# Expert logits and softmax of a soft mixture of experts in two halves of the experts, with far sums, gates and output-bias matmuls moved into the first group

**Profile.** The page is one execution under the profiler, slowest core; times in us unless marked ns, Lnnn a source line. Parts: engine busy times, 40 slices in busy tenths (PEclk is TensorE's granted clock), DMA queues, the critical chain, the costliest instruction groups (busy, mean ns, idle before and its releaser), DMA issues.

```text
span 371.0 us, 7443 instructions
## 1 busy us (share of the span) xinstructions
PE 346.3 (93%) x2468; PEld 322.2 (87%) x2468; DVE 277.0 (75%) x454; ACT 243.8 (66%) x519; POOL 53.6 (14%) x84
## 2 busy tenths in 40 slices
PE   6299999974999999999999999999999999999993
PEld 6288776654899999999999999999999999999992
DVE  0123367898588897898988788888988987898841
ACT  1212456546688768787878787687878787877830
POOL 3012003104003203110320022032003201200000
PEclk9758599998999999999999999999999999999996
DMA  6998000000027465546546664555466366546112
GB/s 192 245 276 216 0 0 2 2 0 0 2 81 207 113 199 151 162 139 171 180 120 204 170 188 124 181 150 158 150 171 192 107 207 186 175 129 167 33 27 64
DMA packets 25839, 48.60 MB, mean 131 GB/s; under 512 B 3136, under 2 KB 14944, under 8 KB 25824
## 3 DMA queue, kind: packets, MB, share of 16 engines
q1 hardware_dynamic: 25824, 48.40, 45.5%
HBM read 41.71 MB, written 0.39 MB: 113 GB/s over the span
## 4 chain that ended last, share of the span: by engine, by line
PE 87%; DMA 4%; DVE 4%; SPq 2%; ACT 2%; issue 0%; DVEq 0%
PE EO L864 20%; PE EO L865 9%; PE R L821 8%; PE R L848 7%; PE R L849 6%; PE R L850 6%; PE R L853 6%; PE R L852 6%; PE Y L878 4%; PE R L714 3%; DMA pe_exp<-xT_dram 2%; PE R L741 2%; DMA eog<-eot 2%; PE R L740 2%; DVE pe_exp L579 1%; PE R L910 1%
## 5 line engine op out<-in xcount | busy, mean ns | idle before, releaser
L864 PE MATMUL EO<-w2s,hh 128*128 128x384 f32 x384 | 114.1, 361 | 0.0
L865 PE MATMUL EO<-w2s,hl 128*128 128x192 f32 x384 | 96.1, 250 | 0.0
L356 ACT ACTIVATE hf<-R,rawA 128x256 f32<-128x256 f32 x192 | 77.5, 467 | 13.4 <-PE R L853 13.0
L864 PEld LDWEIGHTS EO<-w2s,hh 128*128 128x128 f32 x384 | 72.3, 188 | 1.9 <-issue 1.9
L865 PEld LDWEIGHTS EO<-w2s,hl 128*128 128x128 f32 x384 | 73.4, 191 | 0.0
L505 DVE TENSOR_TENSOR hl<-hf,hh 128x512 fp32r<-128x512 f32 x96 | 63.5, 690 | 4.1
L848 PE MATMUL R<-xABh,w1h 128*128 128x256 f32 x192 | 55.6, 290 | 1.0 <-DVE xCl L521 1.0
L849 PE MATMUL R<-xABl,w1h 128*128 128x256 f32 x192 | 54.3, 283 | 0.0
L850 PE MATMUL R<-xABh,w1l 128*128 128x256 f32 x192 | 54.3, 283 | 0.0
L852 PE MATMUL R<-xCh,w1c 128*128 128x256 f32 x192 | 54.3, 283 | 0.0
L853 PE MATMUL R<-xCl,w1c 128*128 128x256 f32 x192 | 54.2, 283 | 0.0
(11 more groups left out here) (160 smaller groups left out, 529.2 us busy)
## 6 DMA issues: line engine op xcount, KB each, us to landing
rawA<-wA_dram SPq DMA_DIRECT2D x32, 579.0 KB, 5.3
rawA<-wA_dram SPq DMA_DIRECT2D x32, 384.0 KB, 3.5
rawC<-wC_dram SPq DMA_DIRECT2D x32, 192.0 KB, 4.2
eog<-eot SPq DMA_DIRECT2D x64, 96.0 KB, 2.9
pe_exp<-xT_dram SPq DMA_DIRECT2D x4, 384.0 KB, 9.1
eog<-wtokT_dram SPq DMA_DIRECT2D x1, 576.0 KB, 3.6
phA<-phi_dram SPq DMA_DIRECT2D x1, 512.0 KB, 7.9
wat<-wattnAB_dram SPq DMA_DIRECT2D x1, 384.0 KB, 8.9
```

Source lines behind the costliest of these rows:

```text
L356: g = nc.scalar.activation(hf[:, at:at + ROWS], R[:, k, m * ROWS:(m + 1) * ROWS], ACT.Gelu, bias=rawA[:, slot, H + HT * D + t:H + HT * D + ...
L864: mm(EO[:, r, 0:2 * D], hh[:, par, t, rows], w2s[:, par, t, :], start=(t == 0), stop=False)
L865: x = mm(EO[:, r, 0:D], hl[:, par, t, rows], w2s[:, par, t, 0:D], start=False, stop=(t == HT - 1))
```

**Old kernel.**

| What | Value |
|---|---|
| Time, median of 3 executions | 365.53 us (365.52 to 365.99) |
| Span of the profiled execution | 371.0 us (its own time outside the profiler is not recorded apart from the three above) |
| PE / DVE / ACT / POOL busy | 93% / 75% / 66% / 14% |
| Chain that ended last: PE, DVE, ACT | 87%, 4%, 2% |
| First DVE pass over logits (L578) starts | 67.60 us |
| PE busy from 95 to 150 us, granted clock | all of it, 1.00 |
| One f1 (30 matmuls, 0.12 us apart on the chain) | 3.6 us, the first one 3.85 us |
| Both halves of f2 of expert 0, on the chain | 102.58 to 105.97 us |
| Output-bias matmuls (L893) | 97.22 us, 1.56 us |
| DVE from uE (L631) to the instruction behind gates | 88.23 to 89.49 us |

**Task.**

```python
# h: tokens (8 x 64, 192 features) after the patch embedding and attention
E, S, H = (32, 32, 768); D = 192
xn   = _l2norm(x, axis=2)                       # x is the layer-normed h
phin = scale * _l2norm(phi, axis=0)
logits = jnp.einsum('bld,des->bles', xn, phin)
d_w = softmax(logits, axis=-1)                  # over the 32 slots of an expert
c_w = softmax(logits.reshape(b, l, E * S), -1)  # over all 1024 slots
slots = jnp.einsum('bld,bles->besd', xn, d_w)
h1 = gelu(jnp.einsum('besd,edh->besh', slots, w1) + b1[:, None, :])
eo = jnp.einsum('besh,ehd->besd', h1, w2) + b2[:, None, :]
return jnp.einsum('bkd,blk->bld', eo.reshape(b, E * S, d), c_w)
```

**Modification.** Logits, maximum, difference, exponential and sum of a tile are done for experts 0 to 15 (the near half) and 16 to 31 (the far half) apart, each in one bank. The near halves of all tiles stand before the far halves on TensorE; on VectorE and ScalarE near and far stages interleave by their turn times. The far sums and the gates stand behind the first h_split on VectorE, outside the turns. The gate transposes stand between the two halves of the first f2, in the fourth bank of R, with their copy on ScalarE there too, and the output-bias matmuls stand behind the first half of expert 1's f2. GpSimd waits for the gates inside its first group.

```diff
--- before.py
+++ after.py
@@ -191,9 +191,17 @@
 
             return x[:, :, :].rearrange("p e (s b) -> p (e s) b", b=B)[:, :, 4 * half:4 * half + 4]
 
-        def logit_banks(t):
-
-            return EO[:, :, :] if t == 2 else Y[:, :, :]
+        def logit_bank(t):
+
+            return (EO if t >= 2 else Y)[:, t % 2, :]
+
+        def half_cols(a):
+
+            return slice(512 * a, 512 * a + 512)
+
+        def half_experts(a):
+
+            return slice(E // 2 * a, E // 2 * a + E // 2)
 
         def turns(*stages):
 
@@ -294,12 +302,13 @@
 
             turns((pow1, (8.7, 13.5, 17.8, 22.6)), (phi_pow, (20.9,)), (pow2, (33.4, 37.0, 39.1, 44.5)),
                   (phi_lo, (34.0,)), (first_dwn, (46.0, 53.7, 57.7, 59.4)))
-            pool.wait_ge(gate_up, 1)
 
             def body(j, first, last):
                 for i in range(2):
                     if i == 0:
 
+                        if first:
+                            pool.wait_ge(gate_up, 1)
                         wait(pool, cwT_mm, j)
                         for t in range(NT):
                             x = weights(cws, j, t, gexp)
@@ -419,10 +428,17 @@
                 nc.scalar.activation(phAh, phA[:, :], ACT.Copy)
                 nc.scalar.activation(phCs[0:DC, :], phC[:, :], ACT.Copy).then_inc(phh_up, 1)
 
-            def logits(t):
-
-                act.wait_ge(lgm_up, t + 1)
-                nc.scalar.activation(pe_exp[:, t, :], pe_exp[:, t, :], ACT.Exp).then_inc(lge_up, 1)
+            def half_exp(t, a):
+
+                act.wait_ge(lgm_up, NT * a + t + 1)
+                nc.scalar.activation(pe_exp[:, t, half_cols(a)], pe_exp[:, t, half_cols(a)], ACT.Exp).then_inc(lge_up, 1)
+
+            def near_exp(t):
+                half_exp(t, 0)
+
+            def far_exp(t):
+
+                half_exp(t, 1)
                 act.wait_ge(nM_up, t + 1)
                 nc.scalar.activation(tE[:, t, :], mE[:, t, :], ACT.Exp, bias=nM[:, t:t + 1]).then_inc(tE_up, 1)
 
@@ -433,12 +449,11 @@
                   (values, (21.7, 26.9, 34.7, 36.7)), (exps, (21.9, 25.8, 32.2, 37.3)), (phi_hi, (30.2,)),
                   (pT, (26.8, 32.1, 34.6, 40.2)), (yT, (28.6, 33.2, 36.1, 41.3)),
                   (xnT, (36.4, 40.9, 43.9, 47.1)), (spread, (34.9, 44.3, 45.6, 58.3)),
-                  (logits, (42.8, 49.2, 52.1, 56.2)), (slots_hi_first, (57.3, 61.9)),
-                  (lambda _: nc.scalar.preload_act_table(ACT.Gelu), (56.300000000000004,)),
+                  (near_exp, (42.8, 49.2, 52.1, 54.2)), (slots_hi_first, (57.3, 61.9)),
+                  (far_exp, (55.0, 56.0, 58.0, 59.0)),
+                  (lambda _: nc.scalar.preload_act_table(ACT.Gelu), (59.1,)),
                   (lambda _: w1_split(0, 0, 0, 0), (20.1,)), (lambda _: w1_split(1, 1, 1, 0), (24.3,)),
                   (lambda _: w2_split(0, 0, 0, 0), (47.4,)))
-            act.wait_ge(gT_mm, NT)
-            nc.scalar.activation(gateT[:, :], EO[0:E, 0, :], ACT.Copy).then_inc(gT_up, 1)
             gelu(0, 0, 0, 0)
 
             def body(j, first, last):
@@ -460,6 +475,9 @@
                         wait(act, eo_add, e * 2 + (r - 1))
                         nc.scalar.activation(eol[:, r, :], EO[:, r, D:2 * D], ACT.Copy).then_inc(eo_cp, 1)
                         if r == 0:
+                            if first and i == 0:
+                                act.wait_ge(gT_mm, NT)
+                                nc.scalar.activation(gateT[:, :], R[0:E, G, :], ACT.Copy).then_inc(gT_up, 1)
                             if i == 1:
                                 act.wait_ge(cwT_mm, j + 1)
                                 wait(act, comb, j)
@@ -566,25 +584,34 @@
                 nc.vector.tensor_scalar(xn[:, t, :], h[:, t, :], mv[:, t, 0:1], pwr[:, t:t + 1], ALU.subtract,
                                         ALU.mult).then_inc(xn2_up, 1)
 
-            def bc(x):
-                return x.unsqueeze(2).broadcast_to([P, E, S])
-
-
-            def less_max(t):
-                lg = logit_banks(t).rearrange("p a (e s) -> p (a e) s", s=S)
-                if t == 0:
+
+            def less_max(t, a):
+                lg = logit_bank(t).rearrange("p (e s) -> p e s", s=S)
+                if t == 0 and a == 0:
                     dve.wait_ge(tok_mm, NT)
-                dve.wait_ge(lg_mm, t + 1)
-                link(nc.vector.tensor_reduce(mE[:, t, :], lg, AX.X, ALU.max))
-                nc.vector.tensor_tensor(pe_exp[:, t, :].rearrange("p (e s) -> p e s", s=S), lg, bc(mE[:, t, :]),
+                dve.wait_ge(lg_mm, NT * a + t + 1)
+                link(nc.vector.tensor_reduce(mE[:, t, half_experts(a)], lg, AX.X, ALU.max))
+                nc.vector.tensor_tensor(pe_exp[:, t, half_cols(a)].rearrange("p (e s) -> p e s", s=S), lg,
+                                        mE[:, t, half_experts(a)].unsqueeze(2).broadcast_to([P, E // 2, S]),
                                         ALU.subtract).then_inc(lgm_up, 1)
+
+            def sums(t, a):
+                dve.wait_ge(lge_up, NT * a + t + 1)
+                link(nc.vector.tensor_reduce(sE[:, t, half_experts(a)],
+                                             pe_exp[:, t, half_cols(a)].rearrange("p (e s) -> p e s", s=S), AX.X,
+                                             ALU.add))
+                nc.vector.reciprocal(rE[:, t, half_experts(a)], sE[:, t, half_experts(a)]).then_inc(rE_up, 1)
+
+            def near_max(t):
+                less_max(t, 0)
+
+            def near_sums(t):
+                sums(t, 0)
+
+            def far_max(t):
+
+                less_max(t, 1)
                 nc.vector.tensor_reduce(nM[:, t:t + 1], mE[:, t, :], AX.X, ALU.max, negate=True).then_inc(nM_up, 1)
-
-            def sums(t):
-                dve.wait_ge(lge_up, t + 1)
-                link(nc.vector.tensor_reduce(sE[:, t, :], pe_exp[:, t, :].rearrange("p (e s) -> p e s", s=S), AX.X,
-                                             ALU.add))
-                nc.vector.reciprocal(rE[:, t, :], sE[:, t, :]).then_inc(rE_up, 1)
 
             def phi_square_sum(_):
 
@@ -627,7 +654,7 @@
             def gates(_):
 
                 dve.wait_ge(tE_up, NT)
-                dve.wait_ge(rE_up, NT)
+                dve.wait_ge(rE_up, 2 * NT)
                 link(nc.vector.tensor_tensor(uE[:, :, :], sE[:, :, :], tE[:, :, :], ALU.mult))
                 link(nc.vector.tensor_reduce(uS[:, :], uE[:, :, :], AX.X, ALU.add))
                 link(nc.vector.reciprocal(ru[:, :], uS[:, :]))
@@ -643,10 +670,14 @@
                   (phi_scale, (27.7,)), (score_max, (16.3, 24.9, 31.7, 36.8)),
                   (probs, (25.1, 27.3, 33.3, 39.0)), (phi_lo, (34.4,)), (residual, (32.0, 35.6, 37.7, 43.0)),
                   (norm2, (34.1, 39.4, 39.8, 45.9)), (xnT_lo, (37.1, 42.6, 46.2, 49.1)),
-                  (less_max, (40.1, 46.6, 49.5, 53.5)), (sums, (44.3, 52.0, 56.0, 57.7)), (gates, (60.5,)),
+                  (near_max, (40.1, 46.6, 49.5, 51.0)), (near_sums, (44.3, 50.0, 52.0, 54.5)),
+                  (far_max, (54.0, 55.0, 56.0, 57.0)),
                   (slots_lo_first, (59.3, 63.1)), (lambda _: w1_split(0, 0, 0, 0), (25.6,)),
                   (lambda _: w1_split(1, 1, 1, 0), (30.0,)), (lambda _: w2_split(0, 0, 0, 0), (61.6,)))
             h_split(0, 0)
+            for t in range(NT):
+                sums(t, 1)
+            gates(0)
 
             def body(j, first, last):
                 for i in range(EG):
@@ -785,26 +816,30 @@
                 mm(R[DC:P, t, 3 * P:4 * P], xn[:, t, P:D], ident[:, :], start=True, stop=True)
                 transposes(R[:, t, 2 * P:4 * P], xn, t, t2_mm)
 
-            def logits(t):
+            def logits(t, a):
 
                 c = slice(P * t, P * t + P)
-                if t == 0:
-                    pe.wait_ge(phlA_up, 1)
-                    pe.wait_ge(phlC_up, 1)
-                pe.wait_ge(xnT_up, t + 1)
-                if t == 2:
-                    pe.wait_ge(v_up, NT)
+                if a == 1:
+                    pe.wait_ge(lgm_up, t + 1)
                 else:
-                    wait(pe, lgm_up, min(t, 2))
-                for a in range(2):
-                    bank = logit_banks(t)[:, a, :]
-                    n = slice(512 * a, 512 * a + 512)
-                    mm(bank, uABh[:, c], phAh[:, n], start=True, stop=False)
-                    mm(bank, uABh[:, c], phAl[:, n], start=False, stop=False)
-                    mm(bank, uABl[:, c], phAh[:, n], start=False, stop=False)
-                    mm(bank, uCh[:, c], phCs[:, n], start=False, stop=False)
-                    x = mm(bank, uCl[:, c], phCs[:, n], start=False, stop=True)
-                x.then_inc(lg_mm, 1)
+                    if t == 0:
+                        pe.wait_ge(phlA_up, 1)
+                        pe.wait_ge(phlC_up, 1)
+                    pe.wait_ge(xnT_up, t + 1)
+                    if t == 2:
+                        pe.wait_ge(v_up, NT)
+                bank, n = logit_bank(t), half_cols(a)
```

(39 more changed lines are left out.)

**Forecast.** TensorE, never idle once the expert groups run, was taken to set the time, with VectorE setting the order before. Loss 3.4 minus gain 1.8 gave 1.6, rounded down to 1.4 us longer: 366.9 us, range 365.0 to 368.6.

**After the run.** Slower: a run takes 1.3% more time than it did.

The changed kernel is slower. Its executions took 369.95 to 387.29 us (median 379.18 of 5), those of the kernel before 365.52 to 366.82 us (median 365.99 of 5). The ratio is 1.0134, 95% interval 1.0072 to 1.0195: about 4.9 us. So it is read by distances inside the stages, not by its span.

A forecast was written before the change was run, and what follows sets the result against it.

The forecast's parts named there:

- the mechanism of the loss: Behind expert 0's first layer: VectorE's far sums and gates come late, so TensorE stalls and expert 1's weights are delayed; 3.4 us.
- The gain in front: Ahead of expert 0's first layer: halved stages let it start near 91.65 us instead of 93.45; 1.8 us gained.
- VectorE's third difference of the far half: Ahead of tile 3's copies: at about 84.3 us it holds up ScalarE's far exponential; copies end at 86.6 instead of 88.4.
- The stall at the gate transposes: In expert 0's group: TensorE arrives at +9.15 us, the gates end at +11.3, so it stalls 2.2 us.
- The transposes' own 0.6 us on TensorE's path: Gate transposes in expert 0's group: 0.60 us, hidden in a wait before, now lie on TensorE's path.
- the loss in the first group: From expert 0's first layer on: gate stall 2.2 us, transposes 0.60 and VectorE's lag 0.6, together 3.4 us lost.
- VectorE's lag behind the gates: In expert 1: late VectorE work delays the weights of its second layer by a further 0.6 us.
- The strongest way to the other side: Between the slots' halves: less idle TensorE keeps full clock, gain about 3.4 us, time 365.5 us; chances faster 0.15, same 0.22.

**Why the prediction was right and wrong.**

The forecast was 1.4 us slower (366.9 us, range 365.0 to 368.6); measured were about 4.9 us (ratio 1.0134, and 1.0127 when repeated). The direction and the mechanism of the loss were right, its size was not.

**The main cause** is where the four far sums (the sums over experts 16 to 31) stand. Behind the split of expert 0's hidden values into high and low parts (the hidden split), VectorE has little slack, and its delay passes to TensorE, which sets the time. From the start of expert 0's first layer to the slots of group 1 on TensorE, the kernel before took 25.1 us and the changed one 31.3. With the far sums alone put back ahead of the split this stretch took 27.6 us, and the kernel's ratio to the one before fell from 1.0127 to 1.0005 (interval 0.9966 to 1.0043). The kernel before, with gates, transposes and biases moved as in the change but its logits whole, took 26.0 us there, and 30.0 once four sums that nothing uses stood behind the split.

**The gain in front** was forecast at 1.8 us, from counting VectorE's passes through the halved stages. It measured 2.15: the last residual addition of the attention block (tile 3, on VectorE) 1.0 us earlier, and the way from it to expert 0's first layer 21.2 us instead of 22.35. The number was right, the reason only in part. The copies that the second half of the slots waits for ended 15.95 us behind that residual instead of 17.30. VectorE's last difference that ScalarE waited for ahead of them came only 0.23 us sooner; the string of ScalarE's work from there to the end of the copies shrank from 4.58 to 3.46 us, because the load of the Gelu table, 1.28 us at 85.10 us in the kernel before, now stands behind the copies. The forecast didn't name that move, and put the copies behind VectorE's third difference of the far half (experts 16 to 31); in the trace ScalarE worked without a pause from the second one on (93.24 to 96.70 us). So that the gain came out near 1.8 us is in part luck. No run moved the load alone; its share is read from the trace.

**The stall at the gate transposes** was forecast at 2.2 us, from gates that end 11.3 us and a TensorE that arrives 9.15 us behind the first layer's start. It measured 2.33 us. Both moments came later, by nearly the same: TensorE arrived at 10.9 us and the transposes started at 13.2 us, since the first layer ran partly at half clock and the hidden split behind it ended at 8.2 us instead of 6.5. The transposes' own 0.6 us on TensorE's path came as forecast (0.61 us).

**The step that failed is the sum of the loss in the first group, 3.4 us; it measured 6.2.** One term was missing and one too small.

- The first layer of expert 0 was taken at full clock, because it was so before. In both traces of the changed kernel it ran mostly at the 1.2 GHz level (in the first, granted clock 0.51 from 97 to 106 us). Its second layer started 9.03 us behind the start of the first, against 8.97 us before with 1.50 us of bias matmuls in between: 1.56 us lost that the forecast didn't have.
- VectorE's lag behind the gates, forecast at 0.6 us, measured 1.4. In the changed kernel's trace, behind the transposes' end at 115.75 us, half a second layer and one first layer (5.3 us before) would have brought TensorE to expert 1's second layer at 121.1 us; it started at 122.5. A half clock of 3.4 us covers it in that trace. In the changed kernel with 14 added matmuls ahead of the second half of the slots, the clock stayed full there, the same time was a wait of 1.4 us for VectorE, and the whole stretch took 31.1 us. So the half clock behind the stall is not a cost of its own.

1.56 + 2.33 + 0.6 + 1.4 = 5.9 of the 6.2 us. The same two terms hold what the forecast lacked: 1.56 + 0.8 of the 2.8 us.

**The strongest way to the other side** was that less idle time between the halves of the slots would keep the clock full, which would bring the gain in front to about 3.4 us. In two traces the second half of the slots did run at full clock (2.05 us instead of 3.6 to 3.8): in the changed kernel with 14 matmuls of ones in that gap, and in the one with far sums and gates both ahead of the hidden split, whose gap was empty. The front then gained 3.3 us (1.0, and 20.1 us instead of 22.35 from the last residual), as forecast for that case. But in both the clock then fell in the first layer. So the clock isn't won by filling that gap. The Trainium skill, "TensorE: Matmul & The Clock Gate", section "What's actually happening", says that the gate's timing is not tied to the kernel's start, so that the moment of a clock change differs from run to run, by 500 ns to either side. The moments differ here too, but by far more. Between 31 and 80 us the clock was low from 37 to 48 and from 55 to 78 us in one trace of the changed kernel, from 46 to 69 us in the other, from 37 to 47 us in the kernel before, from 47 to 71 us in another kernel with whole logits and from 46 to 77 us in another with halved ones, and never in the remaining three. The figure on the page doesn't cover that, and why these stretches come stays open.

**What stays open.** All five traces with halved logits ran the first layer partly at half clock, and none of the three with whole logits did. Why wasn't found. And about 1 us of the measured 4.9 lies in none of the stages compared above (the front gained 2.15 us, the first group lost 6.2, the rest differed by 0.4); it is of the size of the spread between executions.

**What to carry to other kernels.**

Work that is moved off the critical path of one stage needs slack where it lands. An engine can be 75% busy over the whole span and still have next to none in the stretch where the work is put: here 3.5 us of far sums came back as 3.7 us of TensorE's time (31.3 us against 27.6). Look for the engine's idle time in the trace beside the new place (VectorE waited 3.5 us for the first gelu just ahead of the split) before choosing the side. And when a change shifts when TensorE works, carry a term for its clock in the sum. Before a gain is put down to one engine, follow the chain of waits over the others too: here the copies ahead of the slots ended 1.35 us earlier behind the last residual, and 1.1 us of that lay on ScalarE, where a table load had changed its place.

**What the runs showed of the hardware.**

**TensorE's clock moves the time of one program by over 10 us.** The same kernel before took 363.19 to 376.48 us in one set of executions; the three above 373 us had a mean granted clock of 0.943 to 0.957, the other eight 0.959 to 0.987. In the changed kernel's trace the clock was at its lower level from about 55 to 78 us although TensorE counted as busy all that time; from the page of a second trace of the same kernel, the granted clock in 40 slices:

```profile
PEclk9689955896889999999999999999999999999996
```

The fives (47 to 66 us) lie in the attention stage, which has the same instructions in all kernels here.

**GpSimd and VectorE can slow each other.** With the gates late, GpSimd's eight weight products (cws and dwn) run beside the splits of expert 1. They took 7.1 us, and 4.0 us before, when VectorE was half idle; spans on GpSimd are rough, but the four and four follow each other without a gap. Timeline of GpSimd in the changed kernel:

```profile
115.17 3.46 POOL L293 TENSOR_TENSOR cws<-pe_exp,gexp 128x128 f32<-128x128 f32 x4 [22.76 <-DVE gexp L663]
118.59 3.67 POOL L293 TENSOR_TENSOR dwn<-pe_exp,rE 128x128 f32<-128x128 f32 x4
```

VectorE's part of it in the same stretch: two low parts of the hidden split took 1.69 us where they otherwise take 1.29, and the pass over w2s 1.55 instead of 1.35.

```profile
118.84 1.69 DVE L523 TENSOR_TENSOR hl<-hf,hh 128x512 fp32r<-128x512 f32 x2
120.45 1.55 DVE L510 TENSOR_TENSOR w2s<-rawA,w2s 128x1152 fp32r<-128x1152 f32 x1
```

The Trainium skill, "SBUF — State Buffer", section "SBUF: two separate sides", says that a VectorE operation with two inputs in SBUF and a GpSimd operation that reads SBUF lock each other out of a shared pair of ports. These rows agree, as each of them has two such inputs, and in the kernel with far sums and gates ahead of the split, where GpSimd had finished at 92.6 us, the same pass over w2s took 1.35 us at 95.08 us. Not every overlap costs VectorE, though: beside four later products of GpSimd (137.27 to 139.89 us in the changed kernel) that pass took 1.35 us too. Late gates move GpSimd's work to where it adds to VectorE's lag; how much of the loss that is, no run here measured, and with the logits whole the same overlap stood in a first group that took only 26.0 us.
